# A four-layer graph network on one core: the last layer's transfers in units of two pairs, with sixteen copies of the squared adjacency in DRAM

### What is the reference?

```python
def _L3_gnn_ref(r, e, A, W1, b1, W2, b2, Wa, Wd1, bd1, Wd2, bd2):   # e = A = adj
    offsets = jnp.linspace(0.0, CUTOFF, NG, dtype=jnp.float32)      # NG = 64
    width = offsets[1] - offsets[0]
    coeff = -0.5 / (width * width)
    diff = e[:, :, :, None] - offsets
    g = jnp.exp(coeff * diff * diff)
    h = ssp(jnp.einsum('bijg,fg->bijf', g, W1) + b1)                # ssp = softplus - ln 2
    Wf = jnp.einsum('bijf,gf->bijg', h, W2) + b2
    rf = jnp.einsum('bjd,fd->bjf', r, Wa)
    Am = A[:, :, :, None]
    Wf = Wf * Am
    y = jnp.einsum('bjf,bijf->bif', rf, Wf * Am)
    ...
x = _layernorm(x + _L0_gnn_ref(x, adj, ...))   # normalised graph convolution
x = _layernorm(x + _L1_gnn_ref(x, adj, ...))   # a gated recurrence over the 128 nodes
x = _layernorm(x + _L2_gnn_ref(x, adj, ...))   # normalised graph convolution
x = _layernorm(x + _L3_gnn_ref(x, adj, adj, ...))
```

### What was edited?

The 64 staging transfers move from layer 0 into the recurrence and cover four graphs each; `e_rows` is laid out so that the two pairs of a unit lie beside each other. GpSimd computes a2 in the projections of layer 1 already, SyncE stores it, and in the recurrence it is written sixteen times over into `a2_copies` in DRAM. In the last layer a transfer brings a unit of two pairs: 1 MB of e with packets of 8 KB instead of 4 KB, and 2 MB of a2 with packets of 16 KB instead of 8 KB, where each group of 8 partitions reads a copy of its own. Both rings hold three units, that is six pairs. The rf transfers are issued by ScalarE, one unit at a time, and ScalarE squares a unit in one instruction.

```diff
-    e_rows = nc.dram_tensor("e_rows_dram", (B, PPG, 2 * SPREAD, ROWS * P), F32).ap()
+    e_rows = nc.dram_tensor("e_rows_dram", (B, UPG, 2, SPREAD, UNIT, ROWS * P), F32).ap()
+    a2_copies = nc.dram_tensor("a2_copies_dram", (B, UPG, COPIES, UNIT * PAIR_ROWS * P), F32).ap()
...
# layer 0
-            @block.sync
-            def _(sp):
-
-                for b in range(B):
-                    rows = adjt[b].rearrange("(s r) i -> s (r i)", r=ROWS)
-                    sp.dma_start(e_rows[b].rearrange("s (h k) c -> (s h) k c", h=2),
-                                 rows.unsqueeze(1).to_broadcast([2 * PPG, SPREAD, ROWS * P])).then_inc(staged, 16)
...
# layer 1, projections
+            @block.sync
+            def _(sp):
+                for g in range(PAIRS):
+                    sp.wait_ge(sq_ok, g + 1)
+                    sp.dma_start(a2_rows[2 * g:2 * g + 2].rearrange("b j f -> j b f"),
+                                 apart(a2[:, g % 2, :])).then_inc(a2_out[g % 2], 16)
...
+                    if g >= 2:
+                        pool.wait_ge(a2_out[u], 16 * (g // 2))
+                    nc.gpsimd.tensor_tensor(a2[:, u, :], duo(adj_t, g), duo(adj_t, g), ALU.mult).then_inc(sq_ok, 1)
...
# layer 1, recurrence
             @block.sync
             def _(sp):
+                for b in range(0, B, 4):
+                    rows = adjt[b:b + 4].rearrange("b (v w h r) i -> w h (b v) (r i)", w=UNIT, h=2, r=ROWS)
+                    dst = e_rows[b:b + 4].rearrange("b v h k w c -> w h (b v) k c")
+                    for w in range(UNIT):
+                        for h in range(2):
+                            sp.dma_start(dst[w, h], rows[w, h].unsqueeze(1).to_broadcast([4 * UPG, SPREAD, ROWS * P])).then_inc(staged, 16)
+                for u in range(2):
+                    sp.wait_ge(a2_out[u], 16 * (PAIRS // 2))
+                for b in range(0, B, 4):
+                    rows = a2_rows[b:b + 4].rearrange("b (s r) i -> (b s) (r i)", r=UNIT * PAIR_ROWS)
+                    sp.dma_start(a2_copies[b:b + 4].rearrange("b s k c -> (b s) k c"),
+                                 rows.unsqueeze(1).to_broadcast([4 * UPG, COPIES, UNIT * PAIR_ROWS * P])).then_inc(copied, 16)
+                sp.wait_ge(copied, 16 * (B // 4))
                 sp.wait_ge(staged, 16 * B)
...
# preparation of the last layer: the store of a2 goes
-                    if live(0):
-                        sp.wait_ge(sq_ok, g + 1)
-                        sp.dma_start(graphs2(a2_rows, b), apart(a2[:, u, :])).then_inc(a2_out[u], 16)
...
# last layer
-        AB, AG, LEAD = 4, 7, 3
         WS = 4
+        RU = 3
...
-            gauss = ([big[:, 4096 + n * 1024:4096 + (n + 1) * 1024] for n in range(4)] + [more[:, n, :] for n in range(3)])
+            more = cx.enter_context(nc.sbuf_tensor("l3_gauss_more", [P, 2, 2048], F32))
+            gauss = [big[:, 6144:8192], more[:, 0, :], more[:, 1, :]]
+            a2 = [adj_t[:, 0:4096], adj_t[:, 4096:8192], big[:, 2048:6144]]
...
-                    src = e_rows[r // PPG, r % PPG].unsqueeze(1).to_broadcast([2 * SPREAD, NG // SPREAD, ROWS * P])
-                    sp.dma_start(gauss[r % AG], src).then_inc(g_in[r % AG], 16)
...
-                    src = rows_of(a2_rows, b)[s * PAIR_ROWS:(s + 1) * PAIR_ROWS]
-                    sp.dma_start(a2[:, s % AB, :].rearrange("p (j i) -> p j i", i=P),
-                                 src.partition_broadcast(P)).then_inc(a2_in[s % AB], 16)
...
+                for v in range(B * UPG):
+                    if v >= RU:
+                        sp.wait_ge(v_mm, 2 * UNIT * (v - RU) + 2 * UNIT)
+                    src = e_rows[v // UPG, v % UPG].rearrange("h k w c -> (h k) (w c)")
+                    sp.dma_start(gauss[v % RU], src.unsqueeze(1).to_broadcast([2 * SPREAD, NG // SPREAD, UNIT * ROWS * P])).then_inc(g_in[v % RU], 16)
+                    if v >= RU:
+                        sp.wait_ge(ha_ok, 2 * UNIT * (v - RU) + 2 * UNIT)
+                    sp.dma_start(a2[v % RU], a2_copies[v // UPG, v % UPG].unsqueeze(1).to_broadcast([COPIES, P // COPIES, UNIT * PAIR_ROWS * P])).then_inc(a2_in[v % RU], 16)
...
+                def gaussians(v):
+
+                    act.wait_ge(g_in[v % RU], 16 * (v // RU + 1))
+                    nc.scalar.activation(gauss[v % RU], gauss[v % RU], ACT.Square,
+                                         bias=col[:, C_NOFF:C_NOFF + 1]).then_inc(sq_ok, 1)
+                    act.wait_ge(sq_ok, v + 1)
+                    for k in range(UNIT * v, UNIT * v + UNIT):
+                        nc.scalar.activation(wide(gauss, k), wide(gauss, k), ACT.Exp, scale=coeff).then_inc(g_ok, 1)
+
+                def load_rf(v):
+
+                    if v >= 2:
+                        act.wait_ge(rf_mm, 2 * UNIT * (v - 1))
+                    src = rf_parts[v // UPG][:, v % UPG * 32:v % UPG * 32 + 32].rearrange("t (s h r) f -> h t s (r f)", h=2, r=ROWS)
+                    for side in range(2):
+                        act.dma_start(rf_ring[side * NG:side * NG + 3, v % 2, :].rearrange("t (s c) -> t s c", s=UNIT),
+                                      src[side]).then_inc(rf_in[v % 2], 16)
```

More of the change, by code:

```diff
@@ L28 @@
 SPREAD = 8
+COPIES = 16
 HPAIRS = PPG // 2
+UNIT = 2
+UPG = PPG // UNIT
 def is_later(k, d):
@@ L68, in build @@
         staged = sem("adj_staged")
+        copied = sem("a2_copied")
+        a2_out = [sem(f"a2_out{u}") for u in range(2)]
         pick = sb("pick", [P, P], BF16)
@@ L320, in ps @@
                 return cx.enter_context(nc.psum_tensor("l1_" + name, [P, 2, 512], F32))
-            x1, x1t, gt = (tmp(n, [P, 2, 2 * P]) for n in ("x1", "x1t", "gt"))
+            x1, x1t, gt, a2 = (tmp(n, [P, 2, 2 * P]) for n in ("x1", "x1t", "gt", "a2"))
             proj = tmp("proj", [P, 2, 2, 3 * P])
@@ L326, in build @@
             ps_a = cx.enter_context(nc.psum_tensor("l1_ps_a", [P, 2, 2, 512], F32))
-            n_ok, cp_ok, g_ok, t_ok, xt_ok, p_ok, pj_ok, a_ok, ev_ok = (
+            n_ok, cp_ok, g_ok, t_ok, xt_ok, p_ok, pj_ok, a_ok, ev_ok, sq_ok = (
                 cx.enter_context(nc.semaphore("l1_" + n))
-                for n in ("n_ok", "cp_ok", "g_ok", "t_ok", "xt_ok", "p_ok", "pj_ok", "a_ok", "ev_ok"))
+                for n in ("n_ok", "cp_ok", "g_ok", "t_ok", "xt_ok", "p_ok", "pj_ok", "a_ok", "ev_ok", "sq_ok"))
+            @block.sync
[4 more added lines that the diff above has]
+                                 apart(a2[:, g % 2, :])).then_inc(a2_out[g % 2], 16)
             @block.gpsimd
@@ L674, in build @@
         rstd_phase("ln2")
-        rf_ring = big[:, 0:HPAIRS * PAIR_ROWS * P // 2].bitcast(BF16).rearrange("p (s c) -> p s c", s=2)
+        rf_ring = big[:, 0:UNIT * PAIR_ROWS * P // 2].bitcast(BF16).rearrange("p (s c) -> p s c", s=2)
         y_all = big[:, B * P:2 * B * P]
@@ L695, in build @@
             rf_out = [cx.enter_context(nc.semaphore(f"l3p_rf_out{u}")) for u in range(RING)]
-            a2_out = [cx.enter_context(nc.semaphore(f"l3p_a2_out{u}")) for u in range(RING)]
             def graphs2(t, b):
@@ L716, in _ @@
                 for u in range(RING):
-                    sp.wait_ge(a2_out[u], 16 * ((PAIRS + RING - 1 - u) // RING))
                     sp.wait_ge(rf_out[u], 48 * ((PAIRS + RING - 1 - u) // RING))
@@ L728, in body @@
                             pool.wait_ge(q_ok, g - RING + 1)
-                            pool.wait_ge(a2_out[u], g * 4 - u * 4)
                         nc.gpsimd.tensor_tensor(a2[:, u, :], duo(adj_t, g), duo(adj_t, g), ALU.mult).then_inc(sq_ok, 1)
@@ L811, in build @@
         AHEAD, OUT = 2, 3
-        AB, AG, LEAD = 4, 7, 3
         WS = 4
+        RU = 3
         with ExitStack() as cx, nc.Block() as block:
-            more = cx.enter_context(nc.sbuf_tensor("l3_gauss_more", [P, 3, 1024], F32))
-            gauss = ([big[:, 4096 + n * 1024:4096 + (n + 1) * 1024] for n in range(4)] + [more[:, n, :] for n in range(3)])
+            more = cx.enter_context(nc.sbuf_tensor("l3_gauss_more", [P, 2, 2048], F32))
+            gauss = [big[:, 6144:8192], more[:, 0, :], more[:, 1, :]]
+            a2 = [adj_t[:, 0:4096], adj_t[:, 4096:8192], big[:, 2048:6144]]
             ha, ws = (big[:, 2 * B * P + n * 4096:2 * B * P + (n + 1) * 4096].rearrange("p (u c) -> p u c", u=WS) for n in range(2))
-            a2 = adj_t[:, 0:AB * PAIR_ROWS * P].rearrange("p (u c) -> p u c", u=AB)
             ps_v = cx.enter_context(nc.psum_tensor("l3_ps_v", [P, 2, 1024], F32))
@@ L825, in build @@
             rf_in = [cx.enter_context(nc.semaphore(f"l3_rf_in{u}")) for u in range(2)]
-            g_in = [cx.enter_context(nc.semaphore(f"l3_g_in{u}")) for u in range(AG)]
-            a2_in = [cx.enter_context(nc.semaphore(f"l3_a2_in{u}")) for u in range(AB)]
+            g_in = [cx.enter_context(nc.semaphore(f"l3_g_in{u}")) for u in range(RU)]
+            a2_in = [cx.enter_context(nc.semaphore(f"l3_a2_in{u}")) for u in range(RU)]
             def back(b, s, lag):
@@ L842, in all_pairs, with wide @@
```

(36 more changed lines are left out.)

### Where does the old version spend its time?

How to read it: one execution, slowest core, us unless ns; L and a number is a source line. 1 busy time by engine, 2 the same in 40 slices (tenths; PEclk the granted TensorE clock), 3 DMA queues, 4 the chain that set the end, 5 groups by cost and what they waited for, 6 DMA issues and landing times. The chain is left out here.

```text
span 4036.5 us, 68279 instructions
## 1 busy us (share of the span) xinstructions
PE 3710.8 (92%) x26528; PEld 2819.3 (70%) x26528; DVE 2865.0 (71%) x3740; ACT 3122.7 (77%) x3801; POOL 155.7 (4%) x261
## 2 busy tenths in 40 slices
PE   6688886699999999999999999999999999999996
PEld 6577765566677777777777767777767776777774
DVE  4235569676777777777777777777777777777778
ACT  3245554688889888899899888989889888888883
POOL 2110006300000000000000000000000000000000
PEclk9899989899999999999999999999999999999998
DMA  9400001899998989988888998889999999999892
GB/s 296 137 1 1 1 1 43 204 248 245 252 255 265 252 254 256 262 265 263 264 267 261 248 243 256 262 265 255 243 252 264 241 255 242 260 254 254 262 247 68
DMA packets 208862, 874.26 MB, mean 217 GB/s; under 512 B 45344, under 2 KB 61856, under 8 KB 142880
## 3 DMA queue, kind: packets, MB, share of 16 engines
q1 hardware_dynamic: 207952, 868.30, 79.0%
q10 hardware_dynamic: 592, 1.58, 0.1%
HBM read 855.12 MB, written 48.23 MB: 224 GB/s over the span
## 5 line engine op out<-in xcount | busy, mean ns | idle before, releaser
L924 PEld LDWEIGHTS l_ps_y<-big 128*128 128x128 f32 x16384 | 1871.0, 192 | 182.4 <-issue 182.4
L924 PE MATMUL l_ps_y<-big 128*128 128x128 f32 x16384 | 1968.7, 278 | 0.6 <-DVE big L995 0.6
L995 DVE SCALAR_TENSOR_TENSOR big<-big,adj_t 128x1024 f32<-128x1024 f32 x1024 | 1249.2, 1220 | 599.1 <-DMA adj_t<-a_rows_dram 382.4
L963 ACT ACTIVATE big<-l_ps_v,col 128x1024 f32<-128x1024 f32 x1024 | 1086.8, 1113 | 403.4 <-PE l_ps_v L899 400.4
L984 DVE TENSOR_TENSOR big<-l_ps_rf,wt 128x1024 f32<-128x1024 f32 x1024 | 1249.2, 1220 | 194.5 <-PE l_ps_rf L912 192.1
L899 PE MATMUL l_ps_v<-big,w 64*128 64x512 f32 x2344 | 552.9, 591 | 16.6 <-ACT big L954 16.4
L912 PE MATMUL l_ps_rf<-big,pick 64*128 64x512 bf16 x2048 | 395.9, 383 | 90.0 <-DMA big<-adj_parts_dram 43.2
L899 PE MATMUL l_ps_v<-l_gauss_more,w 64*128 64x512 f32 x1752 | 411.7, 589 | 0.0
L912 PEld LDWEIGHTS l_ps_rf<-big,pick 64*128 64x128 bf16 x2048 | 100.4, 93 | 445.2 <-DVE big L984 250.1
L899 PEld LDWEIGHTS l_ps_v<-big,w 64*128 64x128 f32 x2344 | 226.0, 189 | 165.3 <-issue 140.5
L950 ACT ACTIVATE big<-big,col 128x1024 f32<-128x1024 f32 x293 | 324.3, 1147 | 12.1 <-DMA big<-e_rows_dram 12.1
(11 more groups left out here) (119 smaller groups left out, 2324.3 us busy)
## 6 DMA issues: line engine op xcount, KB each, us to landing
adj_t<-a_rows_dram SPq DMA_DIRECT2D x512, 1024.0 KB, 19.3
big<-e_rows_dram SPq DMA_DIRECT2D x293, 512.0 KB, 21.1
l_gauss_more<-e_rows_dram SPq DMA_DIRECT2D x219, 512.0 KB, 20.8
e_rows_dram<-in_adjt_dram SPq DMA_DIRECT2D x64, 512.0 KB, 18.4
adj_parts_dram<-l3p_cut SPq DMA_DIRECT2D x96, 64.0 KB, 1.8
big<-adj_parts_dram SPq DMA_DIRECT2D x256, 24.0 KB
a_rows_dram<-big SPq DMA_DIRECT2D x32, 128.0 KB, 2.0
out_dram<-x_all SPq DMA_DIRECT2D x16, 256.0 KB, 2.4
```

Source lines behind the costliest of these rows:

```text
L924: last = nc.tensor.matmul(ps_y[:, 0:P], ws[:, w, c], ha[:, w, c], start=s == 0 and u == 0 and j == 0, stop=s == PPG - 1 and u == 1 and j = ...
L963: nc.scalar.activation(ha[:, (2 * r + u) % WS, :], ps_v[:, u, :], ACT.Softplus, bias=col[:, C_B1:C_B1 + 1]).then_inc(sp_ok, 1)
L995: nc.vector.scalar_tensor_tensor(dst, dst, -LN2, sides, ALU.add, ALU.mult).then_inc(ha_ok, 1)
```

### How long did it take before?

| | before |
|---|---|
| median of 3 runs | 4070.47 us (4034.64 to 4085.75) |
| the profiled execution's own time | 4038.24 us |
| span of the profile | 4036.5 us |
| PE busy | 3710.8 us (92%) |
| ACT busy | 3122.7 us (77%) |
| DVE busy | 2865.0 us (71%) |
| POOL busy | 155.7 us (4%) |
| moved by DMA | 874.26 MB, mean 217 GB/s |
| mean granted TensorE clock | 0.981 |

### What was predicted before the run?

It took the last layer to be bound by TensorE in part and by transfers elsewhere. From 4,036 us it took 65 (last layer) and 35 (staging), about 3,936; it predicted 3,938 us, range 3,885 to 4,010.

### What happened to the run time?

The edit cost 12.5% of the run time.

| | before | after |
|---|---|---|
| median of 4 runs | 4055.31 us (4034.64 to 4085.75) | 4565.31 us (4550.18 to 4575.85) |
| span of the profile | 4036.5 us | 4548.4 us |
| moved by DMA | 874.26 MB | 941.30 MB |

The changed kernel takes 1.1248 times as long, 95% interval 1.1158 to 1.1338.

The account below looks back on a forecast made before the run.

Parts of the forecast that it names:

- the last layer's transfers as its limit in part of the layer: Last layer: transfers limit at 800 to 960 us (6.59 us a pair) and 3120 to 3520 us (6.41).
- larger packets and sixteen places to read from: Last layer: expected to let all 512 pairs run near 6.09 us, gaining about 65 us.
- TensorE's need: Last layer: 6.09 us a pair, the pace at 1520 to 1920 us, where TensorE is the limit.
- the rewriting of the a2 source: Last layer's a2 transfers: the forecast gives it no term; it says only that the bytes stay the same.
- the premise that engines which read one place hinder each other: Last layer: sixteen engines no longer reading the same 8 KB of DRAM was expected to help lift the transfers.
- this term: Last layer: larger packets, counted with the separate places in one gain of about 65 us.
- some 35 us at layer 0's end: First layer's end: it waits for SyncE's staging; moving that into the recurrence frees about 35 us.
- the copies that are also written there at no cost: Recurrence: 67 MB of copies with 33.5 MB of staging need about 300 us at 332 GB/s, which fits.
- a stretch of at least 340 us without DMA: Recurrence: its DMA share is 0.00 for at least 340 us, room for staging and copies.
- 65 had been forecast: Last layer: 3,118 us plus some 20 to fill and drain, against about 3,205 now; gain about 65 us.
- The prediction's strongest counter-case: Last layer: about 250 GB/s, three-unit rings stall, copies outlast the recurrence; about 4,090 us; slower given 0.05.

### Why was the prediction wrong?

The prediction took the last layer's transfers as its limit in part of the layer, and that was right. The step that failed is the next one: larger packets and sixteen places to read from were to lift the transfers above TensorE's need, and the rewriting of the a2 source that this takes was put at no cost, without a reason. The rate fell to 220 GB/s, where it had been between 248 and 262, and a pair took 7.2 us, where it had taken 6.1 to 6.6 us. In the profiled executions the last layer, from its first filter product to its last outer product, grew from 3208 to 3712 us.

**The main cause is the form of the a2 transfer, not the copies.** To give each group of eight partitions a copy of its own, the change writes the source as 16 groups of 8 where it was one dimension of 128 rows. With everything else equal (packets of 8 KB, one copy read by all), the grouped form took 4403 us and the 128 rows 3937 us: 466 us. In the kernel before, that rewrite alone, with no copies and no other part of the change, cost 335 us (4052 to 4387 us). The median 8 KB packet took 309 ns as 128 rows and 601 ns in groups in the first of these comparisons, 413 and 591 ns in the second. The number of places is not the cause: with 128 rows that each read a place of its own the kernel took 3973 us, in one run. Nor do the runs bear out the premise that engines which read one place hinder each other: in the grouped form sixteen places were 60 us faster than one (4343 against 4403 us), as 128 rows 128 places were 36 us slower than one (3973 against 3937 us), each by a single run on one side.

What the form changes inside a transfer no trace here shows, since a packet's record does not say which partition it serves. The Trainium skill, page "DMA: Bandwidth & Descriptors", section "Rules for kernel authors", asks, so that all 16 engines are used, for an outermost dimension that is a multiple of 16, "ideally the 128 partitions". Both forms fulfil the first part, and the trace agrees: with the sixteen engines busy 1.00 of the time on average, the grouped form uses them all, so the rule does not tell the two apart; only its words in brackets point the way that the runs went. The same page, section "The descriptor swizzle", states that in a 1 MiB transfer to 128 partitions each engine writes to one port of the SBUF; for other shapes it refers to its account of how many engines are used. A grouped form that splits the partitions among the engines in another way, so that two meet at a port, would fit a packet time that about doubles; that is an explanation, and no run here shows it.

**The larger packets cost too.** With the transfers cut into two, the grouped kernel took 4343 instead of 4565 us, about 220 us, by one run. As 128 rows without copies the larger packets took 3978 us at best, in runs uneven up to 4205, against 3891 us with the smaller ones: at least 87 us. Per byte the larger packets were a little slower in the grouped form: 593 ns for 8 KB of e against 279 for 4 KB, 1226 ns for 16 KB of a2 against 584 for 8 KB. The cut halves both the packet and the transfer, so which of the two matters is open. The prediction had counted this term as a gain.

**The staging: right at one end, given back at the other.** The prediction moved the staging into the recurrence to free some 35 us at layer 0's end, and put the copies that are also written there at no cost, since about 300 us of transfers would fit into a stretch of at least 340 us without DMA. The first part held: the stop in layer 0's end went (TensorE busy 35.85 of 40 us at 100 to 140 us, 8.16 before), and the recurrence began at 257 us instead of 294. The second failed. The stretch without DMA begins in the projections of layer 1, and the recurrence itself lasts only about 275 us. In the changed kernel the heavy transfers began near 260 us, the recurrence's engines were done near 530 us, and staging and copies ran until about 575 us. With the copies written the last layer began 47 us later (at 772 us instead of 725, fast form in both), and the medians differ by as much: 3937 against 3891 us.

**What each part is worth.** Without grouped form, large packets and copies, the rest of the change takes 3891 us, where the kernel before took 4037 us on the same chip. In the profiled executions that gain is 137 us: the last layer begins 37 us earlier, which is the staging, and takes 100 us less (3108 instead of 3208 us), which is TensorE's own pace of 6.02 us a pair. That the a2 ring now holds six pairs instead of four is the likely reason for this second part, but it was not run by itself. Put back one after another, writing the copies adds 46 us, the grouped form with its sixteen copies 407 (to 4343), the large packets 222 (to 4565). The kernel before took 4037 to 4055 us on the chips compared, so each step is good to some 20 us, and the split of the last two holds for this order.

The predicted time of 3,938 us is nearly that of the change with the a2 source left as 128 rows and the packets left small, 3937 us. That is luck: there the last layer gained 105 us (3103 us), where 65 had been forecast, and the copies cost 47 us, where nothing had been.

The prediction's strongest counter-case, transfers that stay at about 250 GB/s with rings of three units too short for it (4,090 us), named the right place but not the mechanism, and took the rate of before for the lowest that the transfers could have. The rings were not at fault: with them kept and the form and the packets put back the kernel took 3891 us.

### What carries over to other kernels?

When a transfer's access pattern is rewritten, even for the same bytes, its form is a change of its own: undo it alone before the cause is looked for in what the bytes are or where they lie. An experiment that restores the old source usually restores the old form with it, so a run that keeps the form and takes away the supposed cause is needed; here it overturned the first verdict. And a stretch without DMA in a table by windows is not yet one stage: find the start and end of the stage before work is fitted into it.

### What did the runs show of the hardware?

A transfer to 128 partitions whose source is written as 16 groups of 8 had packets of 8 KB in 584 to 601 ns (median), whether it read one place or sixteen. As 128 rows they took 309 to 314 ns in the changed kernel, from one place or from 128, and 413 ns in the kernel before. At 309 ns an engine moves 26.5 bytes a ns; in groups 13.6 to 14.0 (8192 bytes over the median). The 4 KB packets of e, in groups in every kernel, moved 14.1 to 14.7 bytes a ns (279 to 291 ns); e as 128 rows was not tried. Larger packets were no faster per byte: 16 KB took 1226 ns in groups, and 793 ns as 128 rows in an execution of 4087 us (the best of that kernel took 3978 us). Reading one set of copies over and over instead of fresh ones (4590 against 4565 us), and 4 KB of room between the places (4545 us), brought no gain.
